# Output of the quantized feed-forward, third narrow attention and mixture of experts in one loop of lagged steps

### Which function is being tuned?

```python
# layer 2, feed-forward, on the layer norm of x: quantized to 16 bits by a global maximum
def quantize_a16(x):
    amax = jnp.clip(jnp.max(jnp.abs(x)), 1e-08, None)
    scale = 32767.0 / amax
    return jnp.clip(jnp.round(x * scale), -32768.0, 32767.0) / scale
hidden = gelu(quantize_a16(x) @ W_in + b_in)
out = quantize_a16(hidden) @ W_out + b_out
...
# layer 3, attention: 16 heads of 8 features, 64 queries and 64 keys in a sequence
scores = jnp.einsum('bhqd,bhkd->bhqk', q, k) * scale
scores = scores + outside
attn = jax.nn.softmax(scores, axis=-1)
out = jnp.einsum('bhqk,bhkd->bhqd', attn, v)
...
# layer 3, feed-forward: two of eight experts for each token
logits = jnp.einsum('bsd,ed->bse', x, gate_w)
topk_vals, topk_idx = jax.lax.top_k(logits, TOP_K)
...
expert_out = jnp.einsum('bsd,edh->bseh', x, weight)
out = jnp.einsum('bse,bseh->bsh', weights_full, expert_out)
```

### What does the change do?

The three loops over tiles become one loop of 31 steps, in which each engine takes jobs of all three parts with lags (the experts' sums at steps of their own, and the gate for four groups of four tiles). The last attention's keys and values are formed for 512 tokens at a time: two chunks near the end of the attention before, two around the global maxima of the feed-forward. The first global maximum is taken in four parts, three of them within the attention's loop. In both narrow attentions one subtraction over four banks replaces four, and one 128-column mask product replaces two of 64 columns. Buffers move so that the parts can live side by side.

```diff
+        AHEAD_PE = [(("t", 15), ("K", 0)), (("ot", 14), ("V", 0)), (("av", 15), ("K", 1)), (("ot", 15), ("V", 1))]
+        AHEAD_ACT = [(("t", 15), ("K", 0)), (("ot", 14), ("V", 0)), (("lnt", 13), ("K", 1)), (("ot", 15), ("V", 1))]
...
+        for after, part in ((("tail", 11), 0), (("stats", 14), 1), (("stats", 15), 2)):
+            a2_dve.insert(a2_dve.index(after) + 1, ("largest", part))
...
+        def form_keys(pe, plan, job, at, c):
+            k = plan.bank(job, at)
+            fill(pe, plan, job, at)
+            nc.tensor.matmul(ps(k), wgt(3, "k"), cT[:, c * C1:(c + 1) * C1], start=True, stop=True).then_inc(full[k], 1)
+            ahead["K", c] = (plan, job, at)
+
+        def form_values(pe, plan, job, at, c):
+            k = plan.bank(job, at)
+            fill(pe, plan, job, at)
+            for i in range(TC):
+                for b in range(2):
+                    for r in range(2):
+                        w = wgt(3, "v").rearrange("p (g q c) -> p g q c", q=2, c=DH2)[:, :, r, :]
+                        x = cT[:, c * C1 + i * P + b * S:c * C1 + i * P + (b + 1) * S]
+                        m = nc.tensor.matmul(psum[r * S:(r + 1) * S, k, i * P + b * S:i * P + (b + 1) * S], x, w, start=True, stop=True)
+            m.then_inc(full[k], 1)
+            ahead["V", c] = (plan, job, at)
+
+        def keep_keys(act, plan, job, at, c):
+            k = plan.bank(job, at)
+            filled(act, plan, job, at)
+            nc.scalar.activation(kT3[:, c * C1:(c + 1) * C1], ps(k), ACT.Identity, bias=vec("a3_bk")).then_inc(free[k], 1)
...
-                        for b in range(2):
-                            nc.tensor.matmul(psum[b * S:(b + 1) * S, a.bank(f"s{i}", t), 0:QUAD * S], identb[r, r], m23b[r, n - 2, 0:QUAD * S],
-                                             start=True, stop=False)
+                        nc.tensor.matmul(ps(a.bank(f"s{i}", t), QUAD * S), twiceb[r, :], m23b[r, n - 2, 0:QUAD * S], start=True, stop=False)
...
-                    for i in range(4):
-                        h = slice(i * QUAD, (i + 1) * QUAD)
-                        nc.vector.tensor_tensor(e2[:, u, h, :], ps(i, QUAD * S).rearrange("p (h k) -> p h k", h=QUAD),
-                                                max2[:, u, h].unsqueeze(2).to_broadcast((P, QUAD, S)), ALU.subtract).then_inc(free[i], 1)
+                    nc.vector.tensor_tensor(e2[:, u, :, :].rearrange("p (a h) k -> p a h k", h=QUAD), psum[:, 0:4, 0:QUAD * S].rearrange("p a (h k) -> p a h k", k=S),
+                                            max2[:, u, :].rearrange("p (a h) -> p a h", h=QUAD).unsqueeze(3).to_broadcast((P, 4, QUAD, S)), ALU.subtract) \
+                        .then_inc(free[0], 1)
+                    stored(dve, a, "s0", t)
+                    for i in range(1, 4):
+                        dve.sem_inc(free[i], 1)
...
-        f2 = banks.plan([("out", (2, 3), 2), ("lnt", 7, 5)], TILES, 5)
+        LATE_BANKS = {"s0": 0, "s1": 1, "s2": 2, "s3": 3, "ot": 4, "t1": 5, "t0": 6, "qk": 6, "out": 4, "f2 out": 5, "f2 turn": 7, "lnt": 7, "av": 4, "p0": 7, "p1": 6, "f3 gate": 7}
...
+        G3 = ((0, 4), (4, 8), (8, 12), (12, TILES))
+        GATE_AT = (12, 17, 21, 24)
+        P_AT = (13, 14, 17, 18, 19, 20, 21, 21, 23, 23, 24, 25, 26, 28, 29, 30)
+        LATE_PE = [("f3 gate", 0), ("s", 5), ("qk", 4), ("ot", 7), ("t", 6), ("out", 7), ("f3 p", 0), ("f2 out", 2), ("f2 turn", 3), ("av", 6),
+                   ("lnt", 8)]
+        LATE_ACT = [("qk", 4), ("ot", 7), ("t", 6), ("f3 p", 0), ("f2 round", 0), ("f2 store", 3), ("f3 exp", 0), ("s", 5), ("lnt", 8), ("v", 5)]
+        LATE_DVE = [("tail", 8), ("f3 top", 0), ("max", 5), ("add", 7), ("f2 apply", 3), ("s", 5), ("stats", 7), ("f3 p", 0), ("f2 add", 2),
+                    ("rsum", 6), ("av", 6), ("f3 weights", 0), ("f2 stats", 2), ("f2 whole", 0)]
+        LATE_POOL = [("km", 4), ("f2 root", 3), ("f2 bias", 6), ("tail", 7), ("f3 p", 0)]
+        LATE_STEPS = max(P_AT) + 1
...
+        f2s = banks.plan([("wt", 0, 0), ("K2", 3, 0), ("xmax", 1, 0), ("xall", 2, 0), ("V2", 3, 0)], 1, 0)
...
+        def f2_largest(dve, i):
+            stored(dve, tail_a2.plan, "lnt", At(PARTS2[i + 1] - 1))
+            m = nc.vector.tensor_reduce(sm("x_parts", i, 1), lnT[:, PARTS2[i] * P:PARTS2[i + 1] * P], AX.X, ALU.max, apply_absolute_value=True)
+            f2_link(dve, m)
...
+            form_keys(pe, f2s, "K2", T0, 2)
             all_largest("x_max", f2s, f2_xmax, f2_xtop, "xmax", "xall")
+            form_values(pe, f2s, "V2", T0, 2)
...
+            form_keys(pe, f2h, "K3", T0, 3)
+            form_values(pe, f2h, "V3", T0, 3)
             all_largest("h_max", f2h, f2_hmax, f2_htop, "hmax", "hall")
```

More of the change, by code:

```diff
@@ L408, in dve_setup @@
             nc.vector.tensor_copy(identb[:, :], ident)
+            for r in (slice(0, S), slice(S, P)):
+                nc.vector.tensor_copy(twiceb[r, :].rearrange("p (b k) -> p b k", b=2), ident[r, r].unsqueeze(1).to_broadcast((S, 2, S)))
             nc.vector.tensor_copy(m1b[:, :], mat(const, CONST, "m1"))
@@ L1345, in build @@
             (ATT_PE, pe_order), (ATT_ACT, act_order), (ATT_DVE, dve_order), (ATT_POOL, POOL_END)))
+        for after, part in ((("tail", 11), 0), (("stats", 14), 1), (("stats", 15), 2)):
+            a2_dve.insert(a2_dve.index(after) + 1, ("largest", part))
+        for order, places in ((a2_pe, AHEAD_PE), (a2_act, AHEAD_ACT)):
+            for after, x in places:
+                order.insert(order.index(after) + 1, x)
+        END_BANKS.update(AHEAD_BANKS)
         a2_pool = POOL_END + a2_pool
@@ L1763, in build @@
         a_cleared, a_half, a_built = sem("a_cleared"), sem("a_half"), sem("a_built")
+        kT3, v3 = ctx_tok, w0[:, NW3F + 8:NW3F + 8 + B * S]
+        v3_built = sem("v3_built")
+        ahead = {}
+        last_tiles = {}
+        def form_keys(pe, plan, job, at, c):
[3 more added lines that the diff above has]
+            ahead["K", c] = (plan, job, at)
@@ new lines, in keep_keys, with keep_values, kept @@
+        def keep_keys(act, plan, job, at, c):
+            k = plan.bank(job, at)
+            filled(act, plan, job, at)
+            nc.scalar.activation(kT3[:, c * C1:(c + 1) * C1], ps(k), ACT.Identity, bias=vec("a3_bk")).then_inc(free[k], 1)
+        def keep_values(act, plan, job, at, c):
+            k = plan.bank(job, at)
+            filled(act, plan, job, at)
+            nc.scalar.activation(v3[:, c * C1:(c + 1) * C1], ps(k), ACT.Copy).then_inc(free[k], 1)
+        def kept(eng, what, t):
+            stored(eng, *ahead[what, t.n // TC])
@@ L1765, in attention @@
         def attention(n, before, bias, own=None):
             late = own is not None
-            a = f1 if late else Fills()
-            if not late:
-                banks.plan_jobs([(a, job, t, ATT_BANKS[job]) for kind, t in att_plain(ATT_PE) for job in att_outputs(kind)])
+            a = f1 if late else a3
             if late:
                 before = Tail(a, own, job="lnt0", norm=normF)
-            tail = Tail(a, bias)
+            tail = Tail(a, bias, norm=normA if late else normE)
@@ L1852, in on_act @@
                     tail.store(act, t)
+                if kind == "K":
+                    keep_keys(act, a, "K", t, t.n)
+                if kind == "V":
+                    keep_values(act, a, "V", t, t.n)
                 if kind == "v":
[L1854 to L1857, removed]
+                    u = t.n % 2
+                    if n == 3:
+                        kept(act, "V", t)
+                        x, done = cols(v3, t), v3_built
+                    else:
+                        filled(act, a, "v", t)
+                        x, done = ps(a.bank("v", t), D), free[a.bank("v", t)]
+                    if t.n == 0 and n == 2:
+                        act.wait_ge(a_built, 2)
                     if t.n >= 2:
@@ L1971, in run @@
                 for kind, t in order:
[L1972 to L1982, removed]
+                    if kind == "largest":
+                        f2_largest(e, t)
+                    else:
+                        on(e, kind, t)
+            if late:
+                pe_parts.append(lambda e: run(e, on_pe, a2_pe))
+                act_parts.append(lambda e: run(e, on_act, a2_act))
+                dve_parts.append(lambda e: run(e, on_dve, a2_dve))
+                pool_parts.append(lambda e: run(e, on_pool, a2_pool))
+            else:
+                last_tiles["pe"], last_tiles["act"], last_tiles["dve"], last_tiles["pool"] = on_pe, on_act, on_dve, on_pool
             return tail
@@ new lines, in build, with late_order @@
+        LATE_POOL = [("km", 4), ("f2 root", 3), ("f2 bias", 6), ("tail", 7), ("f3 p", 0)]
+        LATE_STEPS = max(P_AT) + 1
+        def late_order(order):
+            out = []
+            for step in range(LATE_STEPS):
+                for kind, lag in order:
+                    if kind == "f3 p":
+                        out += [(kind, n) for n in range(TILES) if P_AT[n] == step]
```

(143 more changed lines are left out.)

175 lines of the change are left out of this document (82 added, 93 removed).

### What does the profiler show before the change?

The page is one execution under the profiler, slowest core; times in us unless marked ns, Lnnn a source line. Parts: engine busy times, 40 slices in busy tenths (PEclk is TensorE's granted clock), DMA queues, the critical chain, the costliest instruction groups (busy, mean ns, idle before and its releaser), DMA issues.

```text
span 945.8 us, 18237 instructions
## 1 busy us (share of the span) xinstructions
PE 864.2 (91%) x6190; PEld 591.4 (63%) x6190; DVE 642.7 (68%) x1645; ACT 542.5 (57%) x1532; POOL 297.0 (31%) x604
## 2 busy tenths in 40 slices
PE   7898999999999999899998899998999676899886
PEld 6687899988889865344443344444777355577642
DVE  4568667777766656756847656749997466488566
ACT  3465677767677755655353654455767353577524
POOL 4245444555443442000000000022564116333238
PEclk9999999999999998999999999999999689699879
DMA  8500000000000000000000000000000000000001
GB/s 348 107 1 1 2 1 1 2 2 1 2 1 2 1 1 1 1 0 1 1 1 1 0 1 0 1 1 8 19 3 2 0 1 1 1 3 3 1 2 45
DMA packets 7815, 13.44 MB, mean 14 GB/s; under 512 B 4342, under 2 KB 5036, under 8 KB 7468
## 3 DMA queue, kind: packets, MB, share of 16 engines
q1 hardware_dynamic: 7724, 12.27, 4.1%
HBM read 11.22 MB, written 1.05 MB: 13 GB/s over the span
## 4 chain that ended last, share of the span: by engine, by line
PE 65%; DVE 16%; POOL 10%; issue 5%; ACT 3%; DMA 1%; DVEq 0%; SPq 0%; POOLq 0%; ACTq 0%
PE psum L1455 10%; PE psum L732 6%; POOL rstd L493 4%; PE psum L766 4%; PE psum L1833 3%; PE psum L715 3%; PE psum L1818 3%; PE psum L724 3%; POOL arena L1046 2%; PE psum L1792 2%; DVE negmax L956 2%; PE psum L1464 2%; PE psum L794 2%; PE psum L1785 2%; PE psum L1474 2%
## 5 line engine op out<-in xcount | busy, mean ns | idle before, releaser
L490 POOL TENSOR_TENSOR ve<-mv,epsv 128x1 f32<-128x1 f32 x176 | 35.4, 201 | 500.1 <-DVE mv L485 500.1
L1455 PE MATMUL psum<-arena,w1f 128*128 128x512 f32 x240 | 110.5, 596 | 0.0
L856 ACT ACTIVATE arena<-psum,negmax 128x128 f32<-128x128 f32 x256 | 90.6, 407 | 26.8 <-DVE negmax L956 26.8
L493 POOL TENSOR_TENSOR rstd<-ve,epsv 128x1 f32<-128x1 f32 x176 | 97.6, 555 | 13.8
L1455 PEld LDWEIGHTS psum<-arena,w1f 128*128 128x128 f32 x240 | 46.0, 192 | 50.3 <-issue 48.6
L499 DVE TENSOR_SCALAR yln<-x_tok,mv,rstd 128x128 f32<-128x128 f32 x128 | 54.8, 433 | 20.8 <-POOL rstd L493 20.1
L715 PE MATMUL psum<-arena,sclA 128*128 128x128 f32 x512 | 65.0, 282 | 1.0 <-ACT arena L910 1.0
L1046 POOL TENSOR_TENSOR arena<-arena,rsum 128x512 f32<-128x512 f32 x64 | 65.2, 1040 | 0.0
L956 DVE TENSOR_REDUCE negmax<-psum 128x8 f32<-128x1024 f32 x32 | 39.1, 1225 | 35.9 <-PE psum L766 35.9
L856 ACT ACTIVATION_READ_ACCUMULATOR arena<-psum,negmax 128x1 f32 x256 | 63.2, 247 | 0.0
L715 PEld LDWEIGHTS psum<-arena,sclA 128*128 128x128 f32 x512 | 62.2, 198 | 1.4 <-ACT arena L910 1.4
(11 more groups left out here) (331 smaller groups left out, 2018.8 us busy)
## 6 DMA issues: line engine op xcount, KB each, us to landing
w<-in_w0qk SPq DMA_DIRECT2D x2, 512.0 KB, 4.6
w<-in_w0vo SPq DMA_DIRECT2D x1, 1024.0 KB, 7.0
cT<-in_cT SPq DMA_DIRECT2D x1, 1024.0 KB, 14.5
out<-x_tok SPq DMA_DIRECT2D x4, 256.0 KB, 2.0
rows<-in_rows SPq DMA_DIRECT2D x1, 836.0 KB, 11.8
x_tok<-in_x_tok SPq DMA_DIRECT2D x1, 768.0 KB, 9.1
ctx_tok<-in_ctx_tok SPq DMA_DIRECT2D x1, 768.0 KB, 10.3
wa<-in_wa SPq DMA_DIRECT2D x1, 768.0 KB, 15.9
```

Source lines behind the costliest of these rows:

```text
L493: pool.tensor_tensor(rstd[:, u, self.i:self.i + 1], ve[:, u, self.i:self.i + 1], epsv[:, 1:2], ALU.pow) \
L856: m = nc.scalar.activation(e0[:, b, g, :], ps(k, P, j * P), ACT.Exp, bias=negmax0[:, b, g:g + 1], accum_out=sum0[:, b, g:g + 1])
L1455: nc.tensor.matmul(ps(k), w1("e2", j * 384 + arg * D, j * 384 + (arg + 1) * D), f1_Hm[:, n, 2 * j + i, :], start=False, stop=False)
```

### How long did it take before?

| | before |
|---|---|
| median of 3 runs | 949.93 us |
| the profiled execution's own time | 947.61 us |
| its span in the profile | 945.8 us |
| PE (matmul) busy | 864.2 us, 91% |
| PE weight load busy | 591.4 us, 63% |
| DVE busy | 642.7 us, 68% |
| ACT busy | 542.5 us, 57% |
| POOL busy | 297.0 us, 31% |
| mean granted TensorE clock | 0.956 |

### Faster or slower?

Change in run time: -1.5%.

The changed kernel takes 935.94 us (median of 4 runs, 932.7 to 937.51), beside 950.25 us for the kernel before (median of 4 runs): the ratio is 0.985, with a 95% interval of 0.9828 to 0.9872. It is faster by 14.3 us, where 38 were forecast.

What follows compares the result with a forecast made beforehand. PE and DVE, nearly equal and in order, bound the merged loop at 115 us; filling 10, drain 10 and waits 5 make 138 to 140 in place of 175.5. So 949.9 - 36 - 2 = 912 us, range 896 to 928.

Steps and rivals of the forecast that it cites:

- the 36 us forecast: Output loop, attention and last stage merged: 138 to 140 us in place of 175.5, taken as 36 us off.
- a floor of 115 us: Merged loop: PE about 7.2 us a tile, 115 us for 16 tiles, with DVE nearly equal at 112.
- 10 us for filling: Start of the merged loop: filling adds about 10 us to the 115 us floor.
- 10 for the drain: Behind the last attention tile: routing, four last tiles and store add another 10 us.
- 5 for waits across engines: Merged loop: cross waits and shared PSUM banks add some 5 us.
- VectorE's time per tile: Merged loop: DVE 1.4 (output) + 3.9 (attention) + 1.9 (last stage) us, less some 0.45; about 7 with four routing groups.
- One subtraction in place of four: Attention tile on DVE: one subtraction over 1,024 elements replaces four of 416 ns, saving some 0.45 us.
- Two readings of TensorE's rows: Last stage of the kernel before: PE costs 1.75 us a tile, and DVE decides experts alone at its start.
- The 2 us for work moved into waits: Around the global maxima: keys and values fall mostly into waits, maximum in parts shortens a 1.83 us wait; together 2 us.
- The rival named in the prediction: Merged loop: 31 steps wait for banks 4 to 7, 5.8 us each, 180 us; kernel 953 us; slower by over 0.2%: 0.03.

### Why was the prediction wrong?

**What held, and what of it was luck.** The prediction read three loops that each fill and drain, with two engines half idle, and had them overlap in one. That direction held: the loops shrank from 175.5 to 155.5 us, 20.0 of the 36 us forecast; the rest of the miss lies ahead of the loops, which began 8.4 us later. On a floor of 115 us for the work, the forecast put 10 us for filling, 10 for the drain and 5 for waits across engines. What each added is VectorE's idle time there: 4.2 us of the 9.5 us of filling, 11.9 of the 37.0 us behind the last attention tile, and 3.0 us of waits for other engines in between. So these three are not where the forecast went wrong. That the drain's figure came out is luck: it was to have four last tiles of experts, and the row of the first experts' products after the last subtraction (at 895.98 us) is

```profile
897.25 1.98 PE L2342 MATMUL psum<-w,lnT 128*128 128x512 f32 x4 [1.51 <-DVE arena L1972]
```

From there on 44 of the 64 such products follow, those of 11 of the 16 tiles. The change's own list of steps (`P_AT`) has it so: the attention's last scores come at step 20, and only five tiles' products stand ahead of them.

**The step that failed: VectorE's time per tile.** The forecast had 7 us a tile, 112 us in all, and no wait of VectorE for itself. VectorE was busy for 121.9 us of a loop of 155.5, and between filling and drain it was idle for another 17.5 us: 7.2 waiting for its own subtraction, 3.0 for TensorE, the rest in gaps that the list of waits does not give to another engine. With the 4.2 and 11.9 us above, these make the 155.5 us. This is the main cause of the small gain, and it shows in the steps ahead of the experts' work. By the forecast's own terms, 1.4 us for the output and 3.9 for the attention less 0.45 for the one subtraction, they should take VectorE 4.85 us; its fixed order made them 6.22. With two small edits, four subtractions put back and one of GpSimd's jobs put ahead of another, the step fell to 5.41 us, near the 5.3 that the separate loops add up to, the loop to 144.6 and the kernel to 919.39 us, 15.5 less than the changed kernel beside it. In the spans 11.2 us of this lie in the loop and 3.4 ahead of it.

- *One subtraction in place of four.* The forecast took four times 416 ns as 1.66 us, which one subtraction would cut by 0.45. But durations of rows overlap: the four occupied 1.33 us, while the one took 1.21 and VectorE then waited 0.44 us for its own result, to hand back the other three banks. The term had the wrong sign, +0.3 us a step in place of -0.45. With four subtractions alone the step fell from 6.22 to 5.89 us and the kernel to 924.19. The Trainium skill's page "VectorE: DVE Perf Modes", section "🎯 Rules for kernel authors", says of chained operations not to fuse them for speed, and to minimize their number and not the semaphores. The trace agrees with the first and not with the second: one operation with a wait behind it held VectorE for 1.65 us, four with none for 1.33.
- *Costs carried over from a loop of its own.* The rounding of the hidden values took 0.427 us in the loop before. In the merged loop GpSimd's spread of the keys, 1.04 us, ran beside it, and it took 0.89 in the steps ahead of the experts' work. With the root of the feed-forward's norm put ahead of that spread in GpSimd's order and nothing else, it took 0.427 again, the step was 5.76 us and the loop 148.5. The Trainium skill's page "SBUF — State Buffer", section "🔬 SBUF: two separate sides", says that VectorE in certain modes and GpSimd share one pair of ports, and that whichever comes first holds it for a whole instruction. The trace agrees that the rounding was held up: the spread ran from 817.07 to about 818.1, and the rounding, begun at 817.50, was over at 818.39. Held until the spread's end and then 0.427 us long, it would have been over at about 818.5, so whether all of it waited is not shown, and that the rounding is in such a mode no run here shows. The maximum read from PSUM was not slowed beside the same spread (1.22 us).

**Two readings of TensorE's rows were off.** For the last stage of the kernel before, the forecast took 1.75 us of TensorE a tile and had VectorE decide the experts alone at its start. The two windows from 900 us have 17.6 and 18.3 us of TensorE for 16 tiles, about 2.2 a tile, and in the first of them, 20 us long, TensorE is busy for 17.6. In the merged loop it was busy for 130.2 us, at a granted clock of 0.90, and not for 115. That did not set the step: edits to the work of VectorE and GpSimd alone shortened it.

**The 2 us for work moved into waits did not come.** The forecast had the keys and values formed ahead fall into TensorE's waits, and the maximum taken in parts shorten a wait. The stretch from the third layer's last mask product to the output loop grew from 47.0 to 53.0 us; it was 52.4 in a second run of the changed kernel, and 50.7 in two runs with edits only behind it. TensorE runs in order, so the four jobs behind that attention's last tiles stand ahead of the products that its layer norm waits for; they took 1.6 to 2.1 us each, and the granted clock was 0.50 between 740 and 760 us. With these four left out, the stretch was 49.8 us. With the four subtractions back and the jobs in, it was 47.3 us at a clock of 1.00. So the jobs cost 0.9 to 3.2 us, and the one subtraction together with the lower clock 3.4 to 5.7; the runs do not part these two, and why the clock stays up with four subtractions is open. The maximum in parts did shorten its own wait: the 1.83 us of before are gone, but 512 keys, 1.9 us at the low clock, now stand in their place on TensorE. With four subtractions the keys took 1.0 us, and no wait came back behind them.

**The rival named in the prediction did not come about.** It had every step wait across engines for banks 4 to 7. From 788.2 to 897.2 us VectorE waited 3.0 of 109.0 us for other engines, and each cut in VectorE's time shortened the step by about as much: 0.33 us for the subtractions, 0.46 for the rounding and 0.81 for both. With the three loops run one behind the other again in the same orders and banks, they took 192.0 us, so merging itself was worth 36.5 us to them.

### What carries over to other kernels?

Before loops are merged, add up the step of the engine that will be full from starts to starts, not from mean durations, and look at what its operations will run beside: an engine with slack (GpSimd here, at 17.7 of 38.3 us) can lengthen the full one's operations. A wait of an engine for its own result is a cost like an operation, and fewer instructions are no gain where they bring one. Work moved into the waits of a run-out still stands in an in-order engine's way, at the clock that this engine has there.

### What did the runs show that was not expected?

A swap of two jobs on an engine that was busy for less than half of the time shortened the loop by 7 us, some 6 of them by itself. Three of the four jobs of keys and values on TensorE took 2.0 to 2.1 us where the granted clock was 0.50, and 1.1 to 1.2 us where it was 1.00. Between 740 and 760 us the clock was 0.50 to 0.81 in four runs with the same code up to there, 0.50 and 0.71 of them in two runs of the same changed kernel, whose medians were 935.94 and 934.91 us; in both runs with four subtractions it was 1.00.
